# Softplus and second-channel filter of the scan layers redistributed over the four engines

**Profiler page.** The page is one execution under the profiler, slowest core; times in us unless marked ns, Lnnn a source line. Parts: engine busy times, 40 slices in busy tenths (PEclk is TensorE's granted clock), DMA queues, the critical chain, the costliest instruction groups (busy, mean ns, idle before and its releaser), DMA issues.

```text
span 274.1 us, 5455 instructions; the slowest of 8 cores (271.7 to 274.1 us)
## 1 busy us (share of the span) xinstructions
PE 238.9 (87%) x2202; PEld 158.2 (58%) x2202; DVE 105.0 (38%) x321; ACT 80.6 (29%) x220; POOL 31.1 (11%) x101
## 2 busy tenths in 40 slices
PE   0589959999889779788979997999999899999983
PEld 0477536555545456555556654666655589889740
DVE  0704111142233214111423443142241257979862
ACT  1113111112113132111112122122322145876561
POOL 8200000000000000000000001310000077000000
PEclk9999997999999999999999999999999999999999
DMA  7999999999999999999999999999999970000004
GB/s 228 300 330 320 340 323 347 328 328 330 336 341 341 337 328 352 337 342 337 347 335 347 335 337 335 348 335 349 337 331 313 308 270 10 2 2 1 2 4 153
DMA packets 8521, 75.54 MB, mean 276 GB/s; under 512 B 1072, under 2 KB 1328, under 8 KB 3504
## 3 DMA queue, kind: packets, MB, share of 16 engines
q1 hardware_dynamic: 8496, 75.19, 81.6%
HBM read 74.14 MB, written 1.05 MB: 274 GB/s over the span
## 4 chain that ended last, share of the span: by engine, by line
DMA 60%; PE 36%; SPq 1%; issue 1%; DVE 1%; ACT 0%
DMA K<-ctx 60%; PE CT_PS L1071 12%; PE S_PS L1296 3%; PE S_PS L1096 2%; PE CTX_PS L1135 2%; PE GEN_PS L1157 1%; PE CT_PS L1157 1%; SPq L323 1%; PE C_PS L1101 1%; PE CTX_PS L1143 1%; PE S_PS L1151 1%; PE CTX_PS L1349 1%; PE CT_PS L1360 1%; PE GEN_PS L1304 1%; PE GEN_PS L1369 1%
## 5 line engine op out<-in xcount | busy, mean ns | idle before, releaser
L1071 PE MATMUL CT_PS<-K,KEYW 128*64 128x256 f32 x1024 | 125.1, 387 | 18.6 <-DMA K<-ctx 18.2
L1071 PEld LDWEIGHTS CT_PS<-K,KEYW 128*64 128x64 f32 x1024 | 71.9, 138 | 53.2 <-issue 18.8
L490 DVE TENSOR_REDUCE NEGMAX<-S_PS 128x1 f32<-128x257 f32 x32 | 13.5, 420 | 98.2 <-PE S_PS L1096 98.2
L880 ACT ACTIVATE PR<-S_PS,NEGMAX 128x257 f32<-128x257 f32 x32 | 15.3, 477 | 104.3 <-DVE NEGMAX L490 104.3
L411 POOL COPY PL<-PR 128x1 f32<-128x1 f32 x32 | 5.9, 184 | 184.5 <-DVE PR L500 184.5
L873 ACT COPY CT<-CT_PS 128x256 f32<-128x256 f32 x32 | 12.0, 374 | 47.8 <-PE CT_PS L1071 47.8
L1096 PE MATMUL S_PS<-CT,QB 128*128 128x257 f32 x64 | 21.7, 421 | 0.1
L1096 PEld LDWEIGHTS S_PS<-CT,QB 128*128 128x128 f32 x64 | 9.6, 190 | 9.9 <-issue 9.6
L1135 PE MATMUL CTX_PS<-PT,C 128*64 128x64 f32 x256 | 14.5, 234 | 0.0
L1109 PE MATMUL PT_PS<-CONSTS,PR 128*128 128x128 f32 x64 | 14.0, 300 | 0.0
L506 DVE TENSOR_TENSOR PD<-PT_PS,CONSTS 32x512 f32<-32x512 f32 x7 | 4.8, 679 | 24.0 <-PE PT_PS L1116 24.0
(11 more groups left out here) (268 smaller groups left out, 271.3 us busy)
## 6 DMA issues: line engine op xcount, KB each, us to landing
K<-ctx SPq DMA_DIRECT2D x25, 2048.0 KB, 26.0
K<-ctx SPq DMA_DIRECT2D x12, 1024.0 KB, 24.0
K<-ctx SPq DMA_DIRECT2D x4, 512.0 KB, 25.1
X<-x SPq DMA_DIRECT2D x1, 1024.0 KB, 5.5
QUERYW<-queryw SPq DMA_DIRECT2D x1, 1024.0 KB, 9.1
out<-XN SPq DMA_DIRECT2D x4, 256.0 KB, 2.6
WA<-wa SPq DMA_DIRECT2D x1, 784.0 KB, 27.1
TAPB<-taps SPq DMA_DIRECT2D x1, 560.0 KB, 21.8
```

The source lines that it names most:

```text
L490: V.reduce_max(NEGMAX[:, i % 2:i % 2 + 1], S_PS[i % 2][:, 0:NKV], AX.X, negate=True).then_inc(max_made, 1)
L880: A.activation(PR[:, i % 2, :], S_PS[i % 2][:, 0:NKV], ACT.Exp, bias=NEGMAX[:, one], scale=1.0, accum_out=SUMS[:, one]).then_inc(exp_made, 1)
L1071: last = mm(CT_PS[i % 2][c * LKV:(c + 1) * LKV, 0:KMAIN], WKV[:, e, :], K[:, i % SLOTS, e, c, :], start=e == 0, stop=e == EC - 1)
```

**Timings so far.**

| | us |
|---|---|
| median of 3 runs (lowest to highest) | 276.39 (275.89 to 277.57) |
| profiled execution, its own time: span of the slowest core (4) | 274.1 |
| the other cores in that execution | 271.7 to 273.7 |
| busy PE, DVE, ACT, POOL | 238.9, 105.0, 80.6, 31.1 |

**Task.**

```python
def _hydra(u, in_w, conv_w, conv_b, dt_bias, A_log, D, fcD_w, norm_w, out_w):
    zxbcdt = u @ in_w.T
    z, xBC, dt2 = ...
    dt_fw = softplus(dt2[..., :NH] + dt_bias)
    dt_bw = softplus(flip(dt2[..., NH:], 1) + dt_bias)
    xBC = silu(causal_conv(xBC, conv_w, conv_b))      # 7 taps, 256 + 32 channels
    xs, Bm, Cm = ...
    y_fw = ssm_scan(x4, dt_fw, -exp(A_log), Bm, Cm)
    y_bw = flip(ssm_scan(flip(x4), dt_bw, ...))
    y = shifted y_fw + shifted y_bw + xs * repeat(xs @ fcD_w.T + D, HD)
    yz = y * silu(z)
    return (yz * rsqrt(mean(yz ** 2) + 1e-5) * norm_w) @ out_w.T
...
h = gelu(x @ w_down.T + b_down)
h = _hydra(h, *hp)
h = _hydra(h, *hp)
```

**Patch.** The bias of the step sizes is added by a matmul with the identity. ScalarE takes magnitude, Exp and Ln, and makes the first tap of both filters; VectorE finishes the softplus in six steps. The second group's second channels are filtered by VectorE from a plain projection instead of by TensorE's seven scaled ones. GpSimd makes the second group's DEC and GH. The order of VectorE's work changes with it.

```diff
-SP_STEPS = 8
+SP_STEPS, SP_ACTS = 6, 3
-SMALL = {"conv0": TAPS, "cbias": FT + 1, "drow": NH, "fcd": FT * NH, "normw": FT, "bdown": 1, "dtb": NH, "alog": NH, "gate": 1}
+SMALL = {"conv0": TAPS, "conv1": TAPS, "cbias": FT + 1, "drow": NH, "fcd": FT * NH, "normw": FT, "bdown": 1, "dtb": GROUPS * WAYS * NH, "alog": NH, "gate": 1}
...
+            def decays(y, g):
+
+                pool.wait_ge(ad_made, y + 1)
+                wait(pool, seg_filled[g], y)
+                pool.tensor_tensor(DEC[:, g, :, :, :], *decays_and_reach(g), ALU.mult).then_inc(dec_made[g], 1)
+
+            def scaled_products(y, g):
+
+                pool.wait_ge(gm_made, GROUPS * y + g + 1)
+                wait(pool, w_made[g], y)
+                pool.tensor_tensor(GH[:, g, :, :, :], *sizes_and_products(g), ALU.mult).then_inc(gh_made[g], 1)
+
+            def both_ways(y, g):
+
+                pool.wait_ge(gh_made[g], 2 * y + 1)
+                pool.tensor_tensor(GH[:, g, 0, :, :], GH[:, g, 0, :, :], GH[:, g, 1, :, :], ALU.add).then_inc(gh_made[g], 1)
+
+            for y in range(LAYERS):
+                decays(y, 1)
+                scaled_products(y, 1)
+                both_ways(y, 1)
...
             def softplus(y, step):
 
-                v, m, na, diff, den, r, kept, ln, e, f = (SP[:, n, :] for n in range(10))
+                e, ln, diff, den, r, f = (SP[:, n, :] for n in range(1, 7))
                 if step == 1:
-                    dve.wait_ge(dt_filled, y + 1)
-                    done = V.tensor_tensor(v.rearrange("p (b h) -> p b h", h=NH), DT_PS[:, 0:GROUPS * WAYS * NH].rearrange("p (b h) -> p b h", h=NH),
-                                           small("dtb").unsqueeze(1).broadcast_to([P, GROUPS * WAYS, NH]), ALU.add)
-                elif step == 3:
-                    dve.wait_ge(sp_exp, y + 1)
+                    dve.wait_ge(sp_act, SP_ACTS * y + 2)
                     done = V.tensor_scalar(diff, e, 1.0, 1.0, ALU.add, ALU.subtract)
                 else:
                     dve.wait_ge(sp_step, SP_STEPS * y + step - 1)
                     if step == 2:
-                        V.tensor_scalar(m, v, 0.0, None, ALU.max)
-                        done = V.scalar_tensor_tensor(na, v, -1.0, v, ALU.mult, ALU.min)
+                        V.scalar_tensor_tensor(den, diff, 0.0, diff, ALU.is_equal, ALU.add)
+                        dve.wait_ge(sp_act, SP_ACTS * y + 3)
+                        done = V.scalar_tensor_tensor(ln, diff, 0.0, ln, ALU.is_equal, ALU.max)
+                    elif step == 3:
+                        done = V.reciprocal(r, den)
                     elif step == 4:
-                        V.scalar_tensor_tensor(kept, diff, 0.0, e, ALU.is_equal, ALU.mult)
-                        done = V.scalar_tensor_tensor(den, diff, 0.0, diff, ALU.is_equal, ALU.add)
+                        done = V.tensor_tensor(r, r, e, ALU.mult)
                     elif step == 5:
-                        done = V.reciprocal(r, den)
-                    elif step == 6:
-                        V.tensor_tensor(kept, kept, m, ALU.add)
-                        done = V.tensor_tensor(r, r, e, ALU.mult)
-                    elif step == 7:
-                        dve.wait_ge(sp_ln, y + 1)
                         done = V.tensor_tensor(f, ln, r, ALU.mult)
                     else:
-                        done = V.tensor_tensor(DT[:, :, :, :].rearrange("p g w h -> p (g w h)"), f, kept, ALU.add)
+                        done = V.scalar_tensor_tensor(DT[:, :, :, :].rearrange("p g w h -> p (g w h)"), DT_PS[:, 0:GROUPS * WAYS * NH], 0.0, f, ALU.max, ALU.add)
                 done.then_inc(sp_step, 1)
 
             def log_decays(y):
@@ -666,13 +683,14 @@
                 out = by_step(CONV[:, :])
                 src = by_step(X0_PS[:, 0:TOK])
                 w = small("conv0", TAPS - 1 - k)
-                if k == 0:
-                    dve.wait_ge(x0_filled, y + 1)
-                    done = V.tensor_scalar(out, src, w, small("cbias", 0), ALU.mult, ALU.add)
-                else:
-                    dve.wait_ge(conv_step, TAPS * y + k)
-                    done = V.scalar_tensor_tensor(out[:, :, k:], src[:, :, 0:L - k], w, out[:, :, k:], ALU.mult, ALU.add)
-                done.then_inc(conv_step, 1)
+                dve.wait_ge(conv_step, TAPS * y + k)
+                V.scalar_tensor_tensor(out[:, :, k:], src[:, :, 0:L - k], w, out[:, :, k:], ALU.mult, ALU.add).then_inc(conv_step, 1)
+
+            def raw_tap(y, k):
+
+                out, src = by_step(CONV1[:, :]), by_step(X1_PS[1][:, 0:GT])
+                dve.wait_ge(raw_step, TAPS * y + k)
+                V.scalar_tensor_tensor(out[:, :, k:], src[:, :, 0:L - k], small("conv1", TAPS - 1 - k), out[:, :, k:], ALU.mult, ALU.add).then_inc(raw_step, 1)
...
                 for step in range(1, SP_STEPS + 1):
                     softplus(y, step)
-                    if 1 < step < SP_STEPS:
-                        tap(y, step - 2)
+                    if step in (3, 5):
+                        tap(y, (step - 1) // 2)
                 log_decays(y)
-                tap(y, TAPS - 1)
-                for g in range(GROUPS):
-                    decays(y, g)
+                for k in range(3, TAPS):
+                    tap(y, k)
+                    raw_tap(y, k - 2)
+                decays(y, 0)
+                for k in range(TAPS - 2, TAPS):
+                    raw_tap(y, k)
                 for g in range(GROUPS):
                     reaching_products(y, g)
                 scaled_products(y, 0)
                 both_ways(y, 0)
                 skip_factors(y, 0)
                 skip_diagonals(y, 0)
-                scaled_products(y, 1)
-                both_ways(y, 1)
                 skip_factors(y, 1)
                 kernel_of_steps(y, 0)
                 skip_diagonals(y, 1)
...
-                act.wait_ge(sp_step, SP_STEPS * y + 2)
-                A.activation(SP[:, 8, :], SP[:, 2, :], ACT.Exp).then_inc(sp_exp, 1)
-                act.wait_ge(sp_exp, y + 1)
-                A.activation(SP[:, 7, :], SP[:, 8, :], ACT.Ln, bias=1.0).then_inc(sp_ln, 1)
+                act.wait_ge(dt_filled, y + 1)
+                wait(act, sp_step, SP_STEPS * y)
+                A.activation(SP[:, 0, :], DT_PS[:, 0:GROUPS * WAYS * NH], ACT.Abs).then_inc(sp_act, 1)
+                act.wait_ge(sp_act, SP_ACTS * y + 1)
+                A.activation(SP[:, 1, :], SP[:, 0, :], ACT.Exp, scale=-1.0).then_inc(sp_act, 1)
+                act.wait_ge(sp_act, SP_ACTS * y + 2)
+                A.activation(SP[:, 2, :], SP[:, 1, :], ACT.Ln, bias=1.0).then_inc(sp_act, 1)
+                act.wait_ge(x0_filled, y + 1)
+                A.activation(CONV[:, :], X0_PS[:, 0:TOK], ACT.Identity, bias=small("cbias", 0), scale=small("conv0", TAPS - 1)).then_inc(conv_step, 1)
+                act.wait_ge(raw_filled, y + 1)
+                wait(act, x1_made, GROUPS * y)
+                A.activation(CONV1[:, :], X1_PS[1][:, 0:GT], ACT.Copy, scale=small("conv1", TAPS - 1)).then_inc(raw_step, 1)
...
                 def second_part(g):
-                    act.wait_ge(x1_filled[g], y + 1)
-                    A.activation(XS[:, 1, tokens(g)], X1_PS[g][:, 0:GT], ACT.Silu, bias=small("cbias", 1)).then_inc(x1_made, 1)
+                    if g:
+                        act.wait_ge(raw_step, TAPS * (y + 1))
+                    else:
+                        act.wait_ge(x1_filled, y + 1)
+                    A.activation(XS[:, 1, tokens(g)], CONV1[:, :] if g else X1_PS[0][:, 0:GT], ACT.Silu, bias=small("cbias", 1)).then_inc(x1_made, 1)
...
             def project(y):
 
+                if y == 0:
+                    pe.wait_ge(early_loaded, 16)
+                mm(DT_PS[:, 0:GROUPS * WAYS * NH], IDENT, small("dtb"), start=True, stop=False, skip_group_check=True)
                 for g in range(GROUPS):
                     wait(pe, *((u0_made, 1) if y == 0 else (u_made[g], y)))
-                    last = mm(DT_PS[:, g * WAYS * NH:(g + 1) * WAYS * NH], U[:, y, of(g), :].rearrange("p b l -> p (b l)"), INW[:, 2 * DIN + NBC:], start=True, stop=True)
+                    last = mm(DT_PS[:, g * WAYS * NH:(g + 1) * WAYS * NH], U[:, y, of(g), :].rearrange("p b l -> p (b l)"), INW[:, 2 * DIN + NBC:], start=False, stop=True,
+                              skip_group_check=True)
                 last.then_inc(dt_filled, 1)
                 mm(X0_PS[:, 0:TOK], INW[:, DIN:DIN + P], U[:, y, :, :].rearrange("p b l -> p (b l)"), start=True, stop=True).then_inc(x0_filled, 1)
 
+                mm(X1_PS[1][:, 0:GT], INW[:, DIN + P:2 * DIN], U[:, y, of(1), :].rearrange("p b l -> p (b l)"), start=True, stop=True).then_inc(raw_filled, 1)
                 wait(pe, lin_copied, 2 * y)
                 states_filtered(y)
-                for g in range(GROUPS):
-                    if g == 1:
-                        turn_c(y)
-                        gates(y)
-                        products(y)
```

(24 more changed lines are left out.)

**After the run.** New time over old: 1.016, so slower.

The changed kernel takes 280.89 us (median) against 276.52 us before on the same chips; the ratio is 1.016, 95% interval 1.0114 to 1.0206, or about 4.4 us more. One disturbed run (299.57 us) lies in that median, and one lies in the median of the last experiment; both are left out of the ratios. The profiled execution has its own time, 282.35 us, and a span of 280.6 us on its slowest core.

A forecast was written before the change was run, and what follows sets the result against it. No transfer bounds the layers; VectorE's reaching products and TensorE's turning set the second, ScalarE's table loads the first. Adding 0 to 0.3 us there and 0 to 0.7 us here, it predicted 276.7 us, range 275.2 to 278.2.

The forecast's parts named there:

- my own sum: Second layer: TensorE reaches the turning near 251, waits for VectorE's reaching products at 252.1 to 252.5, turns at 252.3 to 252.7.
- The second layer's reaching products: VectorE, second layer: loses 0.64 and about 1.1 us, gains 1.7 us of taps, starts 0.4 us later; done 252.1 to 252.5.
- The turning: TensorE, second layer: overwrites the bank the reaching products read, so waits for them; put at 252.3 to 252.7, before 252.36.
- the whole layer: Second layer, following from when TensorE turns the channels: 0 to 0.3 us longer.
- The first layer: First layer: softplus waits for ScalarE's table load ending at 232.66, ScalarE gains three operations; 0 to 0.7 us longer.
- The load ahead of the segments: ScalarE, first layer: the table load that stood at 239.04 slides by up to 0.7 us.
- VectorE's last tap: VectorE, first layer: the last second-channel tap ends near 238.9.
- The strongest way to slower: Both layers: GpSimd's new work, about 3 us a layer, slows VectorE; with full slides 279.4 us; slower by over 1% 0.07.

The follow-up runs named there:

- the last experiment: The kernel of before, with only the second group's decays, scaled products and both ways moved to GpSimd: 276.14 us against 276.30, ratio 1.0006.

**Why the prediction was wrong.**

The forecast was 276.7 us, 275.2 to 278.2, no change; measured were 280.89 us and a ratio of 1.016. The main cause is the filter of the second group's second channels, moved from TensorE to VectorE. With that filter alone put back on TensorE the ratio to before fell from 1.016 (1.0114 to 1.0206) to 1.0038 (1.0004 to 1.0073), so it makes some 3.4 of the 4.4 us.

It costs in two ways. VectorE's longer list makes its reaching products (the products of states under the reach mask) late, and the matmuls that turn the channels must wait for them, on every core. And TensorE, with its filter gone, stood idle ahead of the turning for 1.6 us (first layer) and 1.9 us (second layer); on six of eight cores its granted clock then fell from 2.4 to 1.2 GHz while it did the turning and the segments, the matmuls that sum the decays. The two layers took 28.9 us before, 30.7 us after where the clock held, and 33.5 to 33.7 us where it fell twice. With the fourteen removed matmuls put back as mere filler, all eight cores took 30.7 us and the ratio to before fell to 1.0096 (1.0072 to 1.0121): about 1.8 us is the clock.

Step by step:

- That TensorE, 14 matmuls lighter, would reach the turning early and wait for VectorE's reaching products was right, and the wait was in my own sum: free near 251, turning at 252.3 to 252.7. I priced the wait as harmless. This is the step that failed: I took the durations of the turning and the segments from rows at full clock and carried them behind an idle stretch that the kernel before did not have. A fall of the clock cost 1.2 to 1.5 us in a layer, and no term or rival of the forecast held it.
- It is not the only one. With the clock held the layers grew by 1.83 us, for which I had put 0 to 1.0 us. That alone makes 278.35 us, just above the range, and the kernel with the filler, at 1.0096 of before, stands for 279.2. So the sizes below would have missed without the clock.
- The second layer's reaching products were put 6.56 to 6.96 us after the step sizes and came at 6.88, as forecast. The turning was put at 6.8 to 7.2 us and came after 7.31: it started 0.43 us behind the start of the products, and I had left 0.2. Another 0.23 us arose behind the turning. For the whole layer I forecast 0 to 0.3 us; it grew by 0.72 us at full clock (15.59 against 14.87 us).
- The first layer was put at 0 to 0.7 us longer, from ScalarE's table loads; at full clock it grew by 1.10 us (15.13 against 14.03 us). The load ahead of the segments did slide by 0.64 us, but it no longer ended last: ScalarE waited 0.23 us behind it for VectorE. VectorE's last tap was put near 238.9 and came there (238.92 on the same count), and I did not carry that to the turning behind it: the turning came 7.75 us after the step sizes instead of 6.94, and TensorE waited 1.57 us for VectorE. A second thing I did not see shows only when the filter is back on TensorE: the load for Silu comes behind the added operations, so the state products' inputs are late, TensorE waits 0.45 us for them, and the turning comes after 7.51 us.
- The differences between three kernels split the 1.83 us, in this order: GpSimd's part alone in the kernel before 0.07 us (28.97 us); adding the shorter softplus, its bias matmul, the first tap on ScalarE and the new order of VectorE's work, 0.86 us (29.83 us); adding the second channels' taps on VectorE, 0.90 us (30.73 us). The parts meet in the same lists, so in another order they could come out otherwise.
- The strongest way to slower was named as GpSimd slowing VectorE, about 279.4 us. The slowing came, 0.42 us to 1.15 for one addition, and was not the reason: with those products back on VectorE the kernel still took 280.05 us, 1.0158 of before, and in the kernel of before GpSimd's part alone gave 1.0006. There it fell where VectorE would otherwise wait for TensorE and ScalarE. In the changed kernel it stands ahead of ScalarE's copy of the turned channels, which waited 0.54 us for VectorE in the second layer, but taking the products back puts as much work in the same place.

What stays open: why two of the eight cores kept the clock in both layers through the same idle times (1.57 and 1.87 us on core 0, where the others have 1.56 to 1.88); what of the 0.86 us falls on the softplus, on the first tap and on the order, which were not tried apart; and why the filler kernel is 2.6 us above before in the runs (2.0 to 3.3 by its interval) when its layers explain 1.8.

**What to carry to other kernels.**

When work is taken off TensorE, look at what it will do in the freed time: if it waits for the engine that took the work over, nothing is gained, and the matmuls behind the wait may run at half the clock, so price them from slow rows as one of the cases. When an engine's list grows, carry its new end to everything that waits for it, in each layer. Before adding operations to ScalarE, look at which table load stands behind them and what waits for the first function after it. A slowed operation in the trace is no cause until something that ends late waits for it.

**What the runs showed of the hardware.**

- Behind idle stretches of TensorE of 1.56 to 1.88 us, in layers where it was otherwise busy, the granted clock fell from 2.4 to 1.2 GHz on six of eight cores of the changed kernel, and on seven of eight with the products back on VectorE. It did not always fall: core 0 kept it through all four such stretches. Stretches of up to 0.5 us in the layers (the wait for the state products' inputs) were followed by no lower clock on any core.
- At the lower clock four segment matmuls of 256 columns took 1.91 us instead of 1.03, four turning ones 1.22 instead of 0.62. The clock came back while they ran, and one fall cost a layer 1.1 to 1.5 us in these two kernels.
- Beside GpSimd, VectorE's product of 512 columns took 1.39 us instead of 0.68 and its addition of 256 columns 1.15 instead of 0.42. GpSimd's own product of 512 columns took 1.42 us when VectorE had started one just before, while its decays of the same size took 1.04.
